# A recurrent block and an expert layer on one core: gate taken ahead of the decay, feed-forward product in halves, a 15-round search, and shared products inside the bias sums

## The chip, the cores and the metric

The kernel runs on one core of a Trainium2 chip. A core has a matrix engine (PE, with its weight loads PEld), a vector engine (DVE), an activation engine (ACT), a general engine (POOL) that also issues indirect DMAs, and a queue engine (SP) that issues the plain DMAs. Each engine runs its own instructions strictly in order; semaphores tie them together. Matrix results go to eight banks of PSUM. The metric is device time in microseconds (us).

## The reference, cut to what matters

```
x_n = layernorm(x)                                  # 4096 tokens of 128 numbers
# part 1: recurrence, 2 sequences x 2048 steps, 16 heads of 8
h = rms_norm(x_n) * ln1;  xx = shift(h) - h
r, k, v, g, w = products of (h + xx * mu_*) ;  g = silu(g)
decay = exp(-exp(w0 + tanh(xw @ wA) @ wB))
o_t = r_t (S + u k_t v_t);   S = decay_t * S + k_t v_t
x1 = x_n + (groupnorm(o) * g) @ Wo
s  = x1 + gelu(rms_norm(x1) * ln2 @ w1) @ w2
# part 2: 16 experts; each takes the 512 tokens with its highest scores
scores = sigmoid(x_n @ gate_w.T)                    # 4096 x 16
for each expert e: ids = top 512 of scores[:, e]
    out[ids] += scores[ids, e] * (down_e(silu(g_e(x)) * up_e(x)) + down_b)
out += shared_down(silu(shared_gate(x_n)) * shared_up(x_n))
result = x + s * silu(out)
```

## The kernel before, in words

The tokens are cut into 8 segments of 512 columns. Everything is fp32, and one product of 128x128 weights with 512 columns is two matmul instructions (two passes). The order of work is written out by hand per engine; nothing is scheduled by a planner.

**Start.** Rows are normalised and turned; `logits` and `scores` give `score`, 128 rows (16 experts x 8 segments) of 512 scores.

**Search.** For each expert the 512th highest score is found bit by bit in 30 rounds. In a round `search_step(j)` on DVE sets one more bit in a candidate threshold (`cand`, L649), counts the scores at or above it (L652), PE adds the 8 segment counts with `segones` (`total`, L1277), and `update` (L640, L643) keeps the bit if the count is at least 512. Between rounds each engine does a piece of other work, chosen by `if j == ...`: the projections and the scan of segment 0, part of those of segment 1, and the shared expert of all segments: `shared_up` (L1249, L1250) on PE, `shared_step` (L1024, L1025) on ACT, `shared_prod` (L465) on POOL, `shared_down` (L1260) on PE into bank pY, and `shared_out` (L1030) on ACT, which parks the result in `xnT`.

**List.** `choose`, `number`, `place` and `turn` give every chosen token its slot, and `onehots(q)` with `list_quarter(q)` (L1310), four quarters, invert that into token numbers per expert. PE does `bias_sum(c)` (L1268, L1270) of eight segments between the quarters: the parked shared result, through an identity product, plus the chosen scores times `down_b`. ACT copies each out (L1036), and SP writes it to `moe_sum` in DRAM. `idx_out` then releases the first `gather`.

**Passes.** Pass p (1 to 8) has eight steps i. Each step is one quarter of an expert (`expert_step`, L1343 and L1344; `silu_step`, L1041, on ACT; `hid_step`, L746, on DVE), two experts per pass. Around the steps stand: `expert_down` (L1353) and `scale_y` (L753), the scan of segment p on DVE (`scan` L557, `column` L566), the projections of segment c = p + 1 with `tanh`, `decay` (L996, L998) and `gate_next` (L960) on ACT and `own` (L1183, L607), the group norm of segment p - 1 (`center_o`, `squares`, `var` L1204, `log_var`, `rstd`, `normalise`, `w_out` L1211), its rms norm (`rms` L1009, `turn_h2` L1219, `h2_out`), and its feed-forward part (`ff1` L1230, `gelu` L1018, `ff2` L1238). The gate's bank is the one that `own` writes, so `own(c)` waits for `gate_next(c)`. POOL gathers the rows of later experts (L448) and adds the results of earlier ones to `moe_sum` (`scatter`, L457); each scatter waits until all earlier ones have landed.

SP's queue in a pass is: `spread_v(p+1)` (L362 and L365, the second one moving 2 MB), `load_expert` of the pass's second expert (L354, L356), `reload_x`, `load_expert` of the next pass's first expert. `load_expert(e)` waits for `y_made` of expert e - 2, and an expert's first step waits for both halves of its weights.

**End.** After the last scatter has landed SP loads `moe_sum` again, ACT takes the silu, DVE multiplies and adds, and SP stores.

## Time and profile before

| what | us |
|---|---|
| median of 3 runs (567.38 to 568.19) | 567.56 |
| the profiled execution's own time | 568.85 |
| its span, first to last instruction | 567.0 |
| PE busy / DVE busy in the span | 450.0 / 400.8 |
| ACT busy / POOL busy | 256.9 / 280.2 |
| mean granted TensorE clock | 0.931 of full |

The profile is of one execution. A row of a timeline gives start, duration, engine, line, operation, and in brackets the idle time before it with the instruction that ended it; "issue" there means that the profile names no releaser. A row of the groups gives the busy time, the mean of one in ns, and the idle time before them. A row of the stretches gives the busy time of each engine in it, then the granted clock as a share of full speed, the share of the DMA engines and GB/s.

### The profile page before, as it was taken

The numbers are of one execution on the slowest core, as the hardware profiler recorded it, in microseconds if no ns is written. First come the engines' busy times: TensorE is split into PE (matmuls) and PEld (weight loads), VectorE is DVE, ScalarE is ACT, GpSimd is POOL, SyncE is SP. The second block draws the span as 40 slices with busy tenths as digits, with TensorE's granted clock in tenths as the row PEclk, the third lists the DMA queues.
The fourth block names the chain that finished last, engine by engine and source line by source line (L and its number), as shares of the span: only waits on it lengthen the run. The fifth ranks groups of instructions, "written<-read, shape, count | busy, mean of one in ns | idle before, by whom it ended". The sixth has DMA issues, their size and how long they took to land.

```text
span 567.0 us, 6287 instructions
## 1 busy us (share of the span) xinstructions
PE 450.0 (79%) x2106; PEld 263.0 (46%) x2106; DVE 400.8 (71%) x799; ACT 256.9 (45%) x396; POOL 280.2 (49%) x205
## 2 busy tenths in 40 slices
PE   1868778776746889987988998998799899999900
PEld 1443435444532444653753554374365455566600
DVE  7587999988953696596689579659757847725106
ACT  3484443231113465536456455542745555546403
POOL 4960852440029663657277185455717627623340
PEclk9977999998897798998999999899899999999965
DMA  8206760000251831762483193176238304332238
GB/s 224 70 1 151 202 149 0 1 2 19 75 178 50 190 72 25 174 167 36 94 188 79 46 237 83 27 161 176 40 75 206 80 16 105 80 85 33 20 63 251
DMA packets 46784, 55.70 MB, mean 98 GB/s; under 512 B 4832, under 2 KB 39072, under 8 KB 45728
## 3 DMA queue, kind: packets, MB, share of 16 engines
q1 hardware_dynamic: 35488, 46.37, 30.9%
q0 software_dynamic: 11264, 8.92, 10.4%
q8 instruction: 17, 0.28, 0.2%
q14 instruction: 15, 0.12, 0.1%
HBM read 42.43 MB, written 12.85 MB: 97 GB/s over the span
## 4 chain that ended last, share of the span: by engine, by line
PE 59%; ACT 16%; DVE 10%; issue 6%; POOL 5%; DMA 3%; POOLq 0%; SPq 0%; DVEq 0%; ACTq 0%
PE pY L1353 9%; PE pG L1343 8%; PE pU L1344 7%; PE pR L1170 4%; PE pR L1238 4%; PE pO L1196 3%; PE pY L1260 3%; PE pR L1230 2%; PE pG L1249 2%; ACT second L1041 2%; PE pR L1183 2%; PE pU L1250 2%; POOL second L448 2%; ACT L1018 2%; PE pR L1211 2%
## 5 line engine op out<-in xcount | busy, mean ns | idle before, releaser
L457 POOL DMA_INDIRECT moe_sum<-y,idx x64 | 114.9, 1796 | 134.0 <-DVE y L753 119.4
L1041 ACT ACTIVATE second<-pG,ex_bias 128x512 f32<-128x512 f32 x64 | 44.0, 688 | 103.7 <-PE pU L1344 103.6
L557 DVE TENSOR_TENSOR_SCAN state<-dec,state 128x512 f32<-128x512 f32 x64 | 86.3, 1348 | 1.2 <-POOL state L436 1.2
L1343 PE MATMUL pG<-second 128*128 128x512 f32 x128 | 72.5, 650 | 10.8 <-issue 7.0
L746 DVE SCALAR_TENSOR_TENSOR second<-pU,ex_bias,second 128x512 f32<-128x512 f32 x64 | 47.2, 739 | 41.8 <-PE pY L1353 25.9
L1344 PE MATMUL pU<-second 128*128 128x512 f32 x128 | 67.3, 608 | 0.0
L1353 PEld LDWEIGHTS pY<-second 128*128 128x128 f32 x512 | 59.6, 192 | 7.2 <-issue 6.7
L448 POOL DMA_INDIRECT second<-row_table,idx x32 | 38.1, 1190 | 45.1 <-DVE idx L737 36.1
L1353 PE MATMUL pY<-second 128*128 128x128 f32 x512 | 59.8, 275 | 0.0
L566 DVE TENSOR_TENSOR rs<-r,state 128x512 f32<-128x512 f32 x64 | 47.6, 744 | 0.2
L465 POOL TENSOR_TENSOR second<-second 128x512 f32<-128x512 f32 x16 | 20.7, 1298 | 42.3 <-ACT second L1025 42.3
L1343 PEld LDWEIGHTS pG<-second 128*128 128x128 f32 x128 | 22.7, 204 | 40.2 <-issue 32.9
L1344 PEld LDWEIGHTS pU<-second 128*128 128x128 f32 x128 | 25.6, 200 | 33.5 <-issue 33.5
L448 POOL DMA_INDIRECT tmp<-row_table,idx x32 | 35.9, 1121 | 9.3 <-issue 9.3
L1230 PE MATMUL pR<-h2T,w_f 128*128 128x512 f32 x64 | 30.9, 605 | 7.8 <-ACT gl L1018 7.8
L549 DVE SCALAR_TENSOR_TENSOR mix<-xx,vec,hT 128x512 f32<-128x512 f32 x40 | 30.5, 777 | 8.4 <-POOL xx L428 8.4
L1170 PE MATMUL pR<-mix,w_rkvg 128*128 128x512 f32 x64 | 35.8, 660 | 0.0
L1024 ACT ACTIVATE second<-pG 128x512 f32<-128x512 f32 x16 | 9.6, 597 | 48.7 <-PE pY L1260 32.6
L1238 PEld LDWEIGHTS pR<-w_f,gl 128*128 128x128 f32 x256 | 29.8, 192 | 3.8 <-issue 3.8
L582 DVE TENSOR_TENSOR state<-state,k_sb 128x512 f32<-128x512 f32 x48 | 31.1, 689 | 0.1
L1238 PE MATMUL pR<-w_f,gl 128*128 128x128 f32 x256 | 29.9, 275 | 0.0
L594 DVE TENSOR_TENSOR cv<-pO,cv 128x512 f32<-128x512 f32 x8 | 5.5, 689 | 34.3 <-PE pO L1196 34.3
(168 smaller groups left out, 799.1 us busy)
## 6 DMA issues: line engine op xcount, KB each, us to landing
state<-v_dram SPq DMA_DIRECT2D x8, 2048.0 KB, 12.6
second<-in_ex_gu SPq DMA_DIRECT2D x16, 512.0 KB, 3.2
second<-in_ex_dn SPq DMA_DIRECT2D x16, 256.0 KB, 3.5
row_table<-xa SPq DMA_DIRECT2D x8, 288.0 KB, 8.5
state<-in_x SPq DMA_DIRECT2D x4, 512.0 KB, 5.7
v_dram<-v_sb SPq DMA_DIRECT2D x8, 256.0 KB
moe_sum<-y SPq DMA_DIRECT2D x8, 256.0 KB, 2.3
xa<-in_x SPq DMA_DIRECT2D x8, 256.0 KB, 14.4
```

The costliest lines, as they stand in the source:

```text
L448: G.indirect_dma_start(xg[e % EP][:, q, :], None, rows[:, :], bass.IndirectOffsetOnAxis(ap=idx[:, e * NB + q:e * NB + q + 1], axis=0)).the ...
L457: G.indirect_dma_start(moe_sum[:, :], bass.IndirectOffsetOnAxis(ap=idx[:, e * NB + q:e * NB + q + 1], axis=0), y[:, e % 2, q, :], None, co ...
L557: V.tensor_tensor_scan(kvS[:, i, 1:SEG + 1], dec[c % 2], kvS[:, i, 1:SEG + 1], kvS[:, i, 0:1], ALU.mult, ALU.add).then_inc(scan_done, 1)
L566: V.tensor_tensor(rs[:, i % NRS, :], r_sb[c % 2], kvS[:, i, 0:SEG], ALU.mult).then_inc(rs_ready, 1)
L746: V.scalar_tensor_tensor(hid[:, f, :], pU[f % 2][:, :], ex_bias[:, 1, e * NF + f:e * NF + f + 1], sg[:, f % 2, :], ALU.add, ALU.mult).then ...
L1041: A.activation(sg[:, f % 2, :], pG[f % 2][:, :], ACT.Silu, bias=ex_bias[:, 0, e * NF + f:e * NF + f + 1]).then_inc(sg_ready, 1)
L1170: X.matmul(o[0:LORA, :] if name == "A" else o[:, :], w, mix[:, m, :], start=True, stop=True).then_inc(made[name], 1)
L1230: X.matmul(pR[F_BANK[f]][:, :], w_f1[:, f * P:(f + 1) * P], h2T[:, :], start=True, stop=True).then_inc(made["F"], 1)
L1238: ins = X.matmul(pR[BANK["FO"]][:, b * P:(b + 1) * P], gl[:, f, b * P:(b + 1) * P], w_f2[:, f, :], start=(f == 0), stop=(f == NF - 1))
L1343: X.matmul(pG[f % 2][:, :], wx[:, e % 2, 0, f * P:(f + 1) * P], rhs, start=True, stop=True)
L1344: X.matmul(pU[f % 2][:, :], wx[:, e % 2, 1, f * P:(f + 1) * P], rhs, start=True, stop=True).then_inc(gu_made, 1)
L1353: ins = X.matmul(pY[:, b * P:(b + 1) * P], hid[:, f, b * P:(b + 1) * P], wx[:, e % 2, 2, f * P:(f + 1) * P], start=(f == 0), stop=(f == NF ...
```

## The change

Seven things change at once.

1. **Search in 15 rounds.** A round now tries three thresholds and settles two bits. The 30 bits of a score are split by `scores` into a high part (8 rounds) and 14 low bits (7 rounds), both as exact floats (four more whole-row instructions, and one more in round 8). DVE counts for the first threshold, ACT for the other two with `Sign` and its accumulator output (`signs`), PE adds three columns at once, and `narrow` moves the base. The other work keeps its slots: round r stands in slot 2r.
2. **Shared expert.** The product goes to its own place (`shared_hid`: `gl`, and `xnT` for the later segments), not over its input. `shared_up` starts in slot 7 and goes on through the search, one per round, so four of sixteen come between the small steps behind it. Segments 0 to 3 keep `shared_down` and `shared_out`; for 4 to 7 the down product is accumulated straight in the bank of `bias_sum`, without the identity product. Two of the eight bias sums move behind `spread_list`, the last into bank pG[1].
3. **Expert weights** have a semaphore for each half. `load_gu` waits for the first products of expert e - 2 (`gu_made`) and stands ahead of `spread_v`.
4. **Pass, ACT.** `gate_next(c)` stands ahead of `decay(c)`, and `h2_out` ahead of the silu of step 6.
5. **Pass, PE.** `ff1` and `gelu` are cut in halves: two quarters in step 7, two behind the next pass's first step. `center_o` stands ahead of the V projection.
6. **Pass, DVE.** In step 7 `own` and the column stand ahead of `hid_step`.
7. **End.** The last `expert_down` stands ahead of the last `ff1` and `ff2`, goes to two banks, and is scaled and scattered block by block (`scale_last`).

```diff
+LOW = 14
+ROUNDS = 15
+HIGH_ROUNDS = 8
+NWORK = 2 * ROUNDS
@@ SP
+                def load_gu(e):
+                    if e >= 2:
+                        after(sp, gu_made, (e - 1) * NF)
+                    sp.dma_start(wx[:, e % 2, 0:2, :], d["ex_gu"][e:e + 1]
+                def load_dn(e):
                     if e >= 2:
                         after(sp, y_made, e - 1)
...
+                    if p >= 2:
+                        load_gu(e0 + 1)
                     if p + 1 < NSEG:
                         spread_v(p + 1)
                     if p >= 2:
-                        load_expert(e0 + 1)
-                    if p >= 2:
+                        load_dn(e0 + 1)
                         reload_x(p - 2)
@@ DVE
+                def narrow(r):
+                    v.wait_ge(total_ready, r)
+                    link.step(V.tensor_scalar(met[:, :], pU[1][:, 0:3], -6.0 * CAP - 1.0, 0.0, ALU.is_ge, ALU.add,
+                                              accum_out=passed[:, :]))
+                    link.step(V.tensor_scalar(base[:, r % 2:r % 2 + 1], passed[:, :], -UNITS[r - 1],
+                                              base[:, (r - 1) % 2:(r - 1) % 2 + 1], ALU.mult, ALU.add))
+                def search_round(r):
+                    if r:
+                        narrow(r)
...
+                    V.tensor_scalar(thr[:, :], steps[:, r, :], now, None, ALU.add).then_inc(thr_ready, 1)
+                    v.wait_ge(thr_ready, r + 1)
+                    V.tensor_scalar(gt, eq, thr[:, 0:1], -0.5 * SEG - 1.5 * P - 0.0625, ALU.is_le, ALU.add,
                                     accum_out=cnt[:, 0:1]).then_inc(count_ready, 1)
@@ ACT
+                def signs(r):
+                    act.wait_ge(thr_ready, r + 1)
+                    for i in (1, 2):
+                        ins = A.activation(junk.bitcast(F16)[:, (i - 1) * SEG:i * SEG], eq, ACT.Sign, scale=-1.0, bias=thr[:, i:i + 1],
+                                           accum_out=cnt[:, i:i + 1])
+                    ins.then_inc(signs_counted, 1)
@@ PE
                 def bias_sum(c):
...
+                    if c < EARLY:
+                        X.matmul(bank[:, :], ident[:, :], xnT[:, c, :], start=True, stop=False)
+                    else:
+                        pe.wait_ge(shared_hid_ready, 2 * c + 2)
                     for b in range(NB):
...
+                        if c >= EARLY:
+                            for f in range(2):
+                                X.matmul(bank[:, b * P:(b + 1) * P], shared_hid(c, f)[:, b * P:(b + 1) * P],
+                                         sh_dn[:, f, :], start=(f == 0), stop=False)
...
+                def total(r):
+                    pe.wait_ge(count_ready, r + 1)
+                    pe.wait_ge(signs_counted, r + 1)
+                    X.matmul(pU[1][:, 0:3], segones[:, :], cnt[:, 0:3], start=True, stop=True).then_inc(total_ready, 1)
```

**ACT, steps 5 to 7 of a pass** (`dec` is the decay, `g` the gate, `h2T` the turned rms rows, `gl` the gelu, `second<-pG` the silu of an expert step, `second<-pY` the turned rows of an expert). Before:

```order
L1009 ACTIVATE gl<-x,ms 128x128 x4
L996 ACT_TABLE_LOAD
L996 ACTIVATE dec<-pR,vec 128x512
L998 ACTIVATE dec<-dec 128x512
L960 ACT_TABLE_LOAD
L960 ACTIVATE g<-pR 128x512
L1041 ACTIVATE second<-pG,ex_bias 128x512
L1046 ACTIVATE second<-pY 128x512
L960 ACTIVATE h2T<-pR,vec 128x512
```

The same place now:

```order
L1065 ACTIVATE gl<-x,ms 128x128 x4
L1016 ACTIVATE g<-pR 128x512
L1052 ACT_TABLE_LOAD
L1052 ACTIVATE dec<-pR,vec 128x512
L1054 ACTIVATE dec<-dec 128x512
L1016 ACTIVATE h2T<-pR,vec 128x512
L1099 ACT_TABLE_LOAD
L1099 ACTIVATE second<-pG,ex_bias 128x512
L1104 ACTIVATE second<-pY 128x512
```

The gate moved from behind two table loads and two exponentials to directly behind the rms rows, and the second load now stands ahead of the silu of step 6, behind `h2T`. The number of table loads in the program is the same.

**PE, from step 7 of a pass into the next** (`second` are expert operands, `pR<-h2T` is `ff1`, `pO<-rs` is `add_o`, `pO<-cv` is `center_o`). Before:

```order
L1343 MATMUL pG<-second 128x512
L1344 MATMUL pU<-second 128x512
L1230 MATMUL pR<-h2T,w_f 128x512 x4
L1196 MATMUL pO<-rs,selv 32x512 x4
L1343 MATMUL pG<-second 128x512
L1344 MATMUL pU<-second 128x512
L1170 MATMUL pR<-mix,w_rkvg 128x512
L1188 MATMUL pO<-cv,center 128x512
L1353 MATMUL pY<-second 128x128 x16
```

Now:

```order
L1431 MATMUL pG<-second 128x512
L1432 MATMUL pU<-second 128x512
L1307 MATMUL pR<-h2T,w_f 128x512 x2
L1273 MATMUL pO<-rs,selv 32x512 x4
L1431 MATMUL pG<-second 128x512
L1432 MATMUL pU<-second 128x512
L1307 MATMUL pR<-h2T,w_f 128x512 x2
L1265 MATMUL pO<-cv,center 128x512
L1247 MATMUL pR<-mix,w_rkvg 128x512
L1443 MATMUL pY<-second 128x128 x16
```

The second half of `ff1` moved behind `add_o` and one expert step.

**PE, the end of the program** (names as above; `pR<-w_f,gl` is `ff2`, `pR<-ident,gl` is `turn_h2`). Before:

```order
L1219 MATMUL pR<-ident,gl 128x128 x4
L1343 MATMUL pG<-second 128x512
L1344 MATMUL pU<-second 128x512
L1230 MATMUL pR<-h2T,w_f 128x512 x4
L1343 MATMUL pG<-second 128x512
L1344 MATMUL pU<-second 128x512
L1238 MATMUL pR<-w_f,gl 128x128 x16
L1353 MATMUL pY<-second 128x128 x16
```

Now:

```order
L1431 MATMUL pG<-second 128x512
L1432 MATMUL pU<-second 128x512
L1431 MATMUL pG<-second 128x512
L1432 MATMUL pU<-second 128x512
L1443 MATMUL pY<-second 128x128 x8
L1443 MATMUL pO<-second 128x128 x8
L1307 MATMUL pR<-h2T,w_f 128x512 x4
L1315 MATMUL pR<-w_f,gl 128x128 x16
```

The last two expert steps and the last down product moved ahead of the feed-forward products.

## Rows read from the trace of the kernel before

**Rows 1.** Stretches: search, pass 2, passes 2 to 6; us, busy per engine, clock, DMA.

```profile
33.00:130.00 97.00, 75.30 (x311) 43.69 (x312) 86.81 (x205) 40.21 (x71) 46.81 (x38) 0.94 0.31 74
222.00:270.20 48.20, 43.47 (x195) 24.49 (x191) 36.51 (x63) 25.36 (x37) 27.30 (x18) 0.96 0.49 111
222.00:461.30 239.30, 215.68 (x955) 121.42 (x951) 178.97 (x310) 126.80 (x181) 132.49 (x88) 0.97 0.49 112
```

**Rows 2.** Groups by line: the four DVE instructions of a search round.

```profile
L652 DVE TENSOR_SCALAR_CACHE_REDUCE tmp<-score,cand 128x512 f32<-128x512 f32 x30 | 22.4, 746 | 1.1
L643 DVE TENSOR_TENSOR cur<-cur,kept 128x1 f32<-128x1 f32 x30 | 11.4, 379 | 1.0
L649 DVE TENSOR_TENSOR cand<-cur,bits 128x1 int32<-128x1 int32 x30 | 9.8, 326 | 1.0
L640 DVE SCALAR_TENSOR_TENSOR kept<-pU,cand 128x1 f32<-128x1 f32 x30 | 4.4, 147 | 5.6 <-PE pU L1277 5.0
```

**Rows 3.** Timeline of PE in the search and at the list's end.

```profile
94.86 2.05 PE L1260 MATMUL pY<-sh_dn,second 128*128 128x128 f32 x16
98.18 1.10 PE L1249 MATMUL pG<-xnT,sh_gu 128*128 128x512 f32 x2 [1.15 <-ACT second L1025]
161.35 1.10 PE L1310 MATMUL pU<-second 128*128 128x64 f16 x32
```

**Rows 4.** Groups by line: ACT, one whole-row activation from SBUF, and table loads.

```profile
L998 ACT ACTIVATE dec<-dec 128x512 f32<-128x512 f32 x8 | 5.0, 630 | 0.3
L960 ACT ACT_TABLE_LOAD x15 | 19.2, 1283 | 0.3
```

**Rows 5.** Timeline of DVE: first and last count, and the list.

```profile
33.41 0.75 DVE L652 TENSOR_SCALAR_CACHE_REDUCE tmp<-score,cand 128x512 f32<-128x512 f32 x1
122.08 0.75 DVE L652 TENSOR_SCALAR_CACHE_REDUCE tmp<-score,cand 128x512 f32<-128x512 f32 x1
136.16 0.69 DVE L695 CAST tmp<-pG 128x512 int32<-128x512 f32 x1
155.24 1.22 DVE L720 TENSOR_TENSOR second<-second,tokval 128x2048 f16<-128x2048 f16 x1
```

**Rows 6.** Who waited for whom: PE in passes 2 to 6; us, times, longest.

```profile
PE pR L1183 <- ACT g L960: 11.3, 5, 2.3
PE pG L1343 <- issue: 7.0, 5, 1.9
PE pR L1230 <- ACT gl L1018: 4.9, 5, 1.0
```

**Rows 7.** Timeline of pass 2: gate on ACT, own product on PE.

```profile
258.95 0.60 ACT L960 ACTIVATE g<-pR 128x512 f32<-128x512 f32 x1
259.60 1.84 PE L1183 MATMUL pR<-ruk,headones 128*128 128x512 f32 x2 [2.25 <-ACT g L960]
```

**Rows 8.** Timeline of SP's queue in pass 3.

```profile
278.78 0.34 SPq L354 DMA_DIRECT2D second<-in_ex_gu  x1
```

**Rows 9.** Timeline of DVE and PE: the loop from one group norm to the next.

```profile
240.10 0.75 DVE L746 SCALAR_TENSOR_TENSOR second<-pU,ex_bias,second 128x512 f32<-128x512 f32 x1 [0.46 <-ACT second L1041]
262.09 0.69 DVE L566 TENSOR_TENSOR rs<-r,state 128x512 f32<-128x512 f32 x1
269.17 1.06 PE L1196 MATMUL pO<-rs,selv 128*32 128x512 f32 x8
282.56 1.02 PE L1204 MATMUL pR<-og,headmean 128*128 128x512 f32 x2
288.29 0.75 DVE L746 SCALAR_TENSOR_TENSOR second<-pU,ex_bias,second 128x512 f32<-128x512 f32 x1 [0.46 <-ACT second L1041]
```

**Rows 10.** Chain of waits: landing of the last but one expert's scatter.

```profile
529.16 3.25 DMA moe_sum<-y,idx
```

**Rows 11.** Timeline of the end: last down product, last expert's first scatter.

```profile
535.48 3.74 PE L1353 MATMUL pY<-second 128*128 128x128 f32 x32
540.22 1.55 POOL L457 DMA_INDIRECT moe_sum<-y,idx  x1 [9.52 <-DVE y L753]
```

301 lines of the change are left out of this document (186 added, 115 removed).

## The prediction

> **What bounds the kernel now.** I read the busy times by stretch first. In the search (33 to 130 us) DVE is busy 86.8 of 97.0 us and PE 75.3, ACT only 40.2 [rows 1]: DVE sets the pace. In a pass PE is busy 43.5 of 48.2 us, DVE 36.5, ACT 25.4, POOL 27.3 [rows 1]: PE sets the pace there, and what it doesn't work it waits. The list of waits for passes 2 to 6 names three, once each in every pass: 11.3 us in all for the gate on ACT, 7.0 with no releaser, 4.9 for a gelu [rows 6]. At the end the last scatter starts at 540.22, after POOL idled 9.52 us for the last scaling [rows 11]. So four places are priced: search and list, passes, and end.
>
> **Search, DVE.** The four instructions of a round took 22.4 + 11.4 + 9.8 + 4.4 = 48.0 us in 30 rounds [rows 2]. A new round has one count (0.75, the same form) and three tiny ones. Their nearest rows are 0.15 (L640) and 0.33 to 0.38 (L649, L643) [rows 2]; I take 0.16, since each has one tensor input as L640 has one in SBUF. 15 rounds cost 15 x (0.75 + 3 x 0.16) = 18.5 us. Preparing the scores adds four whole-row instructions and round 8 one, at most 5 x 0.75 = 3.7. DVE is relieved of 48.0 - 18.5 - 3.7 = 25.8 us and keeps 61 of the 86.8.
>
> What makes L643 slower than L640? Both are one column wide, 379 and 147 ns on average [rows 2]; L643 reads two SBUF tensors, L640 one and one from PSUM. The Trainium skill, "SBUF — State Buffer", section "Who interferes with whom", says that a DVE instruction with two SBUF inputs waits for a GpSimd instruction that reads SBUF, that a plain tensor_scalar may in its two-port form, and that the form with an accumulator doesn't. By it `met` and the count stay flat. Were `base` and `thr` to pay as L643 does, the rounds would take 15 x 2 x 0.2 = 6 us more, and the total would be 523 instead of 517.
>
> **Search, PE and ACT.** PE loses 15 totals, four down products (2.05 each) and four of the sixteen pairs of up products from this stretch [rows 3]; it keeps about 75 - 4 - 8 - 8 = 55 us. ACT gains 30 sign rows. No row shows ACT with an accumulator output: the lower bound is the plain row, 0.63 [rows 4], the upper one adds an instruction like the smallest DVE one each, 0.15 [rows 2], 4.5 us in all. I take 0.63, 19 us, so ACT is at 59. No engine is full any more, and the chain decides: total, three small DVE steps, two signs, total. In a steady round DVE does count, product and scan (0.75 + 0.8 + 1.3), then the small steps 0.5, the signs 1.2 and the total 0.3 follow: some 3.6 us with hops partly covered. Where a down product stands in the round, PE needs 0.3 + 2.0 + 1.9 = 4.2. The mean is 3.9 us, against 2 x 3.06 = 6.1 before ((122.08 - 33.41) / 29 per bit round [rows 5]). But the first nine rounds hold waits that the round now inherits: ACT is in order, and `take_v`, `tanh`, `decay` and `take_k` stand in front of a round's signs, each waiting for a product that PE does behind the last total. Laying the instructions out by their row lengths gives totals at 36, 43, 48, 53, 63, 67, 74, 79, 83 and 90 us, then five of 3.9: the last total at 110, against 123.5. Gain 13.5 us. I keep 5 to 18 as bounds: all rounds at 4.5, or none of the stalls.
>
> **List.** `sums`, `offsets` and the turn now stand behind four pairs of up products; that gives back 1.4 us, and the slots are turned at 124 instead of 136.16 [rows 5]. DVE then needs the same 155.24 + 1.22 - 136.16 = 20.3 us for the quarters, to 144.3. Before, PE was later than that: its last quarter ended at 162.45 [rows 3], 6.0 us behind DVE's 156.46, held by eight bias sums. Now six stand ahead of it, the last of them a little longer (eight more small products, 1 us net), so PE ends some 1.6 us behind DVE, at 146. The list is 16.5 us early; the gathers and the first expert follow, since gather and POOL's other work between keep their lengths. The two bias sums and their writes now run beside the gather. DVE still waits for them before it scans segment 1; that takes its slack of some 8 us, and I subtract 0.5. **Search and list: -16 us, bounds -8 to -22.**
>
> **Passes.** The gate needed two loads of 1.28 and two exponentials first [rows 4]; now only the rms rows. It is taken 3.9 us earlier, before PE reaches `own`. The 2.3 us are gone, and with them the slow product: 1.84 us against 1.02 of such a pair elsewhere [rows 7, 9], and about 0.6 in the next. The wait without a name is for weights: the second expert's `load_gu` was issued at 278.78, behind the 2 MB spread [rows 8]; ahead of it, it lands long before. Its 7.0 us are 1.4 a pass. The gelu's 1.0 us is covered by `add_o` and an expert step. Together (11.3 + 7.0 + 4.9) / 5 + 1.4 for the slow products = 6.0 us a pass. The mean pass took 239.3 / 5 = 47.9 [rows 1], so 41.9 would be left: PE without a pause.
>
> What is late next is a loop through all engines. DVE works from the hidden product at 240.10 to the column at 262.09 + 0.69, 22.7 us, of which 0.6 was a wait for `own`; from `add_o` at 269.17 to the end of `var` at 283.5 PE does 14.3, plus the second half of `ff1`, 1.7; from there to the next such hidden product (288.29), through Ln, Exp and three loads, 4.8 [rows 9]. Sum 22.1 + 16.0 + 4.8 = 42.9. I take 43.2 against 47.9: **five passes give 23.5 us**, bounds 10 (one 2 us wait comes back in each) and 30 (PE never waits). Moving `h2_out` ahead of the silu of step 6 delays that silu by some 2 us; its hidden product has an expert step and `ff1` as cover. Pass 1 has gate and gelu wait but no weight wait, -3.5; pass 7 the gelu wait, -1.
>
> **End.** The last down product can start when its hidden product is there, at 529 instead of 535.48, and ends at 532.5. The scatter must wait for the one before, landed at 529.16 + 3.25 = 532.4 [rows 10], and starts 7.6 us before 540.22 [rows 11]. `ff1` and `ff2`, now behind, end at 541 beside the scatters (5.6 of issue and 3.3 of landing, to 541.5) and are used only after the reload. **-7.5 us.** If `ff2` came later than the reload, 1 or 2 of it would be lost.
>
> **Sum.** 16 + 3.5 + 23.5 + 1 + 7.5 = 51.5. Against the profiled execution's own 568.85 (span 567.0, 1.85 around it) that is 517.3; the median lies 1.3 below that execution, and I say 517.
>
> **Rivals.**
> - *The pass finds another wait.* POOL's scatters, or DVE's 36 us in order, leave 46 us a pass: 14 us given back, 531. For it: DVE would be busy 85% of 43 us. Chance 0.17.
> - *The search is a longer chain*: 0.7 us more in each round for accumulator and hops, 10 us, 527. For it: every round crosses three engines in order. Chance 0.15.
> - *All goes better*: a pass near 41.9 and a search without stalls, 506. Chance 0.11.
> - *PE falls to its low clock.* The granted clock is 0.94 in the search [rows 1] and the pair at 259.60 took 1.84 behind a wait [rows 7]; PE's share in the search falls, and at the low level its 55 us there would be 110 - a round of 7.8 us. Half of the rounds at that level cost about 28 us: 545. The Trainium skill ("TensorE: Matmul & The Clock Gate", section "HAM oscillation — how this bites in real kernels") has it that gaps put the engine back to half clock. Against it: the gaps here are 1 to 2 us, as those of before were. Chance 0.04.
> - *Slower than before.* `h2_out` waits on ACT for a product that stands behind `own` and the decay on PE, and silu, hidden product and the next expert step wait behind it. I have it 2 us late under about 4 us of cover; the gains of the whole change are eaten from 12 us late in each of six passes, which would give 575. Nothing in the rows is that long. Chance 0.03.
>
> **How the numbers follow.** The forecast, 517, has 0.50. From 502 to 537 stand the forecast, the first three rivals and their unknown prices, save a tail of a few hundredths on each side; the clock case and the slower one are left out. A run of this kernel can tell 0.2%, about 1.1 us, from no change. Faster 0.96, same 0.01, slower 0.03.
>
> **What would show it.** A last total near 110 us; rounds of 3.6 to 4.2 us behind the ninth; the last list quarter at 146; in passes 2 to 6 no PE wait for gate, gelu or weights and a length of 43.2 us; the last expert's first scatter directly on the landing of the one before. It is wrong if signs take more than 0.75 us each, if ACT or DVE shows a new wait of over 1 us in each pass, or if the granted clock in the search falls under 0.85.

## The result, and the profile after

| what | before | after |
|---|---|---|
| median, us | 567.47 (4 runs, 567.35 to 568.19) | 527.31 (4 runs, 525.46 to 528.57) |
| profiled execution, us | 568.85 | 527.0 |
| its span, us | 567.0 | 525.2 |
| PE / DVE busy in the span, us | 450.0 / 400.8 | 439.3 / 389.2 |
| ACT / POOL busy, us | 256.9 / 280.2 | 274.4 / 281.5 |
| mean granted clock | 0.931 | 0.943 |

The ratio is 0.9287, 95% interval 0.9258 to 0.9316: 7.1% faster. The forecast was 517 us (502 to 537). The time lies in the range, but 10 us above the forecast, so terms of some 10 us together were too good. In the experiments one run of the sums-first kernel (1137.12 us) and one of the kernel before in each set but the last (595 to 706 us) were in a slower state: the ratios leave them out, the medians do not, and without its slow run the sums-first kernel has 523.94 us instead of 524.32.

Where it went is read best from two marks that both kernels have, the first half of `add_o` in the middle of pass 1 and of pass 7. Timeline of PE, kernel before:

```profile
195.43 1.07 PE L1196 MATMUL pO<-rs,selv 128*32 128x512 f32 x8
479.24 1.71 PE L1196 MATMUL pO<-rs,selv 128*32 128x512 f32 x8
```

Timeline of PE, changed kernel:

```profile
192.25 1.06 PE L1273 MATMUL pO<-rs,selv 128*32 128x512 f32 x8
446.85 1.71 PE L1273 MATMUL pO<-rs,selv 128*32 128x512 f32 x8
```

| stretch | before | after | gain | forecast |
|---|---|---|---|---|
| start to the middle of pass 1 | 195.43 | 192.25 | 3.2 | 16 |
| middle of pass 1 to middle of pass 7 | 283.81 | 254.60 | 29.2 | 28 (3.5 + 23.5 + 1) |
| middle of pass 7 to the end | 87.76 | 78.35 | 9.4 | 7.5 |

(The first mark lies inside pass 1, so a little of the 28 belongs to the first line.) Passes and end did what was forecast or more. The whole miss lies ahead of the middle of pass 1.

**Search.** Stretches of the changed kernel: search, and passes 2 to 6; columns as in [rows 1].

```profile
33.00:116.40 83.40, 59.93 (x203) 31.34 (x202) 56.71 (x139) 53.24 (x117) 37.91 (x30) 0.84 0.36 86
212.70:428.20 215.50, 211.47 (x953) 119.21 (x954) 184.26 (x313) 125.76 (x181) 131.62 (x89) 1.00 0.54 124
```

No engine is full in the search, as forecast, but its last total stands at 116.05 and not at 110, and the granted clock there is 0.84 where [rows 1] had 0.94. Timeline of PE and DVE around the tenth total, and the last one:

```profile
92.71 0.36 PE L1364 MATMUL pU<-cnt,segones 128*128 128x3 f32 x2 [2.24 <-ACT tmp L1117]
97.37 1.94 PE L1273 MATMUL pO<-rs,selv 128*32 128x512 f32 x8
99.24 0.59 PE L1364 MATMUL pU<-cnt,segones 128*128 128x3 f32 x2
99.44 1.12 DVE L598 TENSOR_TENSOR rs<-r,state 128x512 f32<-128x512 f32 x1 [4.86 <-PE pO L1273]
116.05 0.35 PE L1364 MATMUL pU<-cnt,segones 128*128 128x3 f32 x2
```

From 92.71 a round takes 6.5 us and the next 5.7: DVE waits 4.86 us for `add_o` of segment 0, which stands on PE behind a pair of up products, and the count of the next round stands on DVE behind that wait. The parts of a round, groups by line in the search (DVE, then ACT):

```profile
L689 DVE TENSOR_SCALAR_CACHE_REDUCE tmp<-tmp,thr 128x512 f32<-128x512 f32 x15 | 11.2, 746 | 0.5
L687 DVE TENSOR_SCALAR thr<-steps,base 128x3 f32<-128x3 f32 x15 | 7.4, 495 | 0.5
L676 DVE TENSOR_SCALAR base<-passed,base 128x1 f32<-128x1 f32 x15 | 3.2, 214 | 0.5
L1117 ACT ACTIVATE tmp<-tmp,thr 128x512 f16<-128x512 f32 x30 | 21.3, 716 | 11.2 <-DVE thr L687 11.2
L1117 ACT ACTIVATION_READ_ACCUMULATOR tmp<-tmp,thr 128x1 f32 x30 | 5.8, 193 | 0.0
```

The count costs what it did (746 ns, [rows 2]). A sign takes 716 ns, and a second instruction reads its accumulator, 193 ns. L687, which sets the three thresholds, takes 227 ns at its shortest and up to 1090 beside one of POOL's products; timeline of POOL and DVE:

```profile
105.88 1.27 POOL L497 TENSOR_TENSOR gl<-second 128x512 f32<-128x512 f32 x1 [5.86 <-ACT second L1082]
106.35 0.82 DVE L687 TENSOR_SCALAR thr<-steps,base 128x3 f32<-128x3 f32 x1
```

It ends at 107.17, 0.02 us behind POOL's product.

**List.** Timeline of DVE and PE, changed kernel:

```profile
122.51 0.28 PE L1369 MATMUL pU<-cnt,segones 128*128 128x2 f32 x2
123.05 0.16 DVE L706 TENSOR_SCALAR lim<-pU 128x1 f32<-128x1 f32 x1 [2.52 <-PE pU L1370]
124.23 1.64 DVE L709 TENSOR_TENSOR tmp<-tmp 128x512 f32<-128x512 f32 x1
127.83 1.76 DVE L713 SCALAR_TENSOR_TENSOR tmp<-tmp 128x512 f32<-128x512 f32 x1
133.29 0.68 DVE L732 CAST tmp<-pR 128x512 int32<-128x512 f32 x1
155.56 1.10 PE L1398 MATMUL pU<-second 128*128 128x64 f16 x32
```

The slots are turned at 133.29 (before 136.16, [rows 5]) and the last list quarter starts at 155.56 (before 161.35, [rows 3]).

**Entry of pass 1.** Timeline of DVE and PE:

```profile
166.12 0.63 PE L1422 MATMUL pY<-ident,second 128*128 128x128 f32 x4 [1.90 <-DMA second<-row_table,idx]
167.85 1.29 DVE L589 TENSOR_TENSOR_SCAN state<-dec,state 128x512 f32<-128x512 f32 x1 [8.70 <-issue]
172.53 5.73 DVE L589 TENSOR_TENSOR_SCAN state<-dec,state 128x512 f32<-128x512 f32 x1
182.68 2.08 PE L1431 MATMUL pG<-second 128*128 128x512 f32 x2 [4.09 <-DVE second L784]
```

DVE has the list out at 159.2 and then stands for 8.70 us with no releaser named: this is the wait for the eight `moe_sum` writes. The third scan behind that wait runs beside three POOL products and takes 5.73 us where the others take 1.3. PE's second expert step starts at 182.68, against 185.98 before.

**Passes.** Waits of PE from 212.7 to 428.2 us, which are passes 2 to 6 of the changed kernel and answer to [rows 6]:

```profile
PE pO L1273 <- DVE rs L598: 1.9, 3, 1.1
PE pY L1443 <- DVE second L784: 1.6, 4, 0.4
```

The three waits of [rows 6] are gone. Passes 2 to 6 take 215.5 / 5 = 43.1 us each; PE is busy 98% of that, idle 4.0 us in all, with the full clock.

**End.** Timeline of PE and POOL, and a line of the chain of waits; they answer to [rows 10, 11]:

```profile
495.39 2.02 PE L1443 MATMUL pY<-second 128*128 128x128 f32 x16 [1.61 <-issue]
499.06 1.55 POOL L485 DMA_INDIRECT moe_sum<-y,idx  x1 [1.98 <-DMA moe_sum<-y,idx]
495.54 3.25 DMA moe_sum<-y,idx
```

The last expert's first scatter starts on the landing of the one before (495.54 + 3.25 = 498.79), as forecast.

### The profile page after: what moved, and what is told of

It is laid out like the page before. It is cut to its first block, busy times and chain, and to the rows that moved or that the text cites. A ratio compares the mean times of both kernels' runs of the same rounds, so it can differ in the third digit from the quotient of the medians.

```text
span 525.2 us, 6252 instructions
## 1 busy us (share of the span) xinstructions
PE 439.3 (84%) x2068; PEld 254.8 (49%) x2068; DVE 389.2 (74%) x750; ACT 274.4 (52%) x452; POOL 281.5 (54%) x205
## 4 chain that ended last, share of the span: by engine, by line
PE 56%; DVE 25%; ACT 8%; issue 5%; DMA 3%; POOL 1%; POOLq 0%; DVEq 0%; SPq 0%; ACTq 0%
PE pY L1443 8%; PE pG L1431 7%; PE pU L1432 6%; PE pR L1247 5%; DVE state L589 5%; PE pR L1315 5%; PE pR L1307 4%; DVE rs L598 3%; ACT tmp L1117 3%; PE pO L1273 3%; DVE mix L581 2%; PE pG L1326 2%; PE pU L1327 2%; PE pY L1478 2%; DVE state L614 2%
## 5 line engine op out<-in xcount | busy, mean ns | idle before, releaser
L589 DVE TENSOR_TENSOR_SCAN state<-dec,state 128x512 f32<-128x512 f32 x64 | 94.1, 1470 | 9.9 <-issue 8.7
L784 DVE SCALAR_TENSOR_TENSOR second<-pU,ex_bias,second 128x512 f32<-128x512 f32 x64 | 47.3, 740 | 35.0 <-PE pY L1443 25.2
L1431 PE MATMUL pG<-second 128*128 128x512 f32 x128 | 69.4, 625 | 4.2 <-DVE second L784 4.1
L1443 PEld LDWEIGHTS pY<-second 128*128 128x128 f32 x496 | 57.5, 192 | 12.6 <-issue 7.4
L1443 PE MATMUL pY<-second 128*128 128x128 f32 x496 | 58.5, 276 | 3.2 <-issue 1.6
L473 POOL DMA_INDIRECT second<-row_table,idx x32 | 36.3, 1136 | 32.5 <-DVE idx L775 23.4
L598 DVE TENSOR_TENSOR rs<-r,state 128x512 f32<-128x512 f32 x64 | 45.3, 707 | 5.5 <-PE pO L1273 4.9
L473 POOL DMA_INDIRECT tmp<-row_table,idx x32 | 37.4, 1170 | 9.3 <-issue 9.0
L497 POOL TENSOR_TENSOR gl<-second 128x512 f32<-128x512 f32 x12 | 16.3, 1359 | 36.3 <-ACT second L1082 31.8
L1075 ACT ACTIVATE gl<-pR 128x512 f32<-128x512 f32 x32 | 18.4, 596 | 22.1 <-PE pR L1307 22.0
L1117 ACT ACTIVATE tmp<-tmp,thr 128x512 f16<-128x512 f32 x30 | 21.3, 716 | 11.2 <-DVE thr L687 11.2
## 6 DMA issues: line engine op xcount, KB each, us to landing
state<-v_dram SPq DMA_DIRECT2D x8, 2048.0 KB, 12.8
```

The costliest lines, as they stand in the source:

```text
L473: G.indirect_dma_start(xg[e % EP][:, q, :], None, rows[:, :], bass.IndirectOffsetOnAxis(ap=idx[:, e * NB + q:e * NB + q + 1], axis=0)).the ...
L589: V.tensor_tensor_scan(kvS[:, i, 1:SEG + 1], dec[c % 2], kvS[:, i, 1:SEG + 1], kvS[:, i, 0:1], ALU.mult, ALU.add).then_inc(scan_done, 1)
L598: V.tensor_tensor(rs[:, i % NRS, :], r_sb[c % 2], kvS[:, i, 0:SEG], ALU.mult).then_inc(rs_ready, 1)
L784: V.scalar_tensor_tensor(hid[:, f, :], pU[f % 2][:, :], ex_bias[:, 1, e * NF + f:e * NF + f + 1], sg[:, f % 2, :], ALU.add, ALU.mult).then ...
L1431: X.matmul(pG[f % 2][:, :], wx[:, e % 2, 0, f * P:(f + 1) * P], rhs, start=True, stop=True)
L1443: ins = X.matmul(half[:, b * P:(b + 1) * P], hid[:, f, b * P:(b + 1) * P], wx[:, e % 2, 2, f * P:(f + 1) * P], start=(f == 0), stop=(f == ...
```

## The experiments

All ratios are to the kernel before, which ran on the same chip in the same rounds; the changed kernel has 0.9287 (0.9258 to 0.9316). The runs stand on four chips, and the kernel before alone spans 565.5 to 573.8 us on them, so differences of a few us between medians are read with the traces beside them. "The middle of pass 1" is the first mark above, and "the list's end" is the end of the last list quarter on PE.

### First group: what the search, the list and the entry lost

**Late wait.** DVE's wait for the `moe_sum` writes stands where `y` is first overwritten.

```diff
                 idx_out()
-                for t in sum_set:
-                    v.wait_ge(t, 16 * NSEG // 2)
...
+                        if n == NF:
+                            for t in sum_set:
+                                v.wait_ge(t, 16 * NSEG // 2)
                         if f == 1 and e:
                             scale_y(e - 1)
```

> The changed kernel, with one edit on DVE: the wait for the eight moe_sum writes moves from behind the list to just ahead of the first scaling in step 5 of pass 1. In the changed kernel DVE ends the list at 159.2 us and then idles 8.70 us until 167.85; the scan at 172.53, beside three POOL products, takes 5.73 us; the hidden product starts at 181.88 behind it and PE's second expert step at 182.68 after 4.09 us of waiting. Theory A (this wait cost the entry of pass 1 most of what the list had won): the scans run from 159.4 us, no scan stands beside those POOL products, the hidden product follows POOL's difference (done at 177.2) and the mix behind it at about 178, PE's step at 178.6; the kernel is 3 to 4 us faster than the changed one, ratio to the kernel before 0.922 against 0.929. Theory B (gathers and POOL set the entry, as they did before): the step stays within 1 us of 182.68, ratio 0.928 to 0.930.

Measured: 520.94 us (517.88 to 523.58), ratio 0.9156 (0.9103 to 0.9209). Timeline of DVE and PE:

```profile
159.12 1.27 DVE L589 TENSOR_TENSOR_SCAN state<-dec,state 128x512 f32<-128x512 f32 x1
170.03 1.09 PE L1423 MATMUL pY<-ident,second 128*128 128x128 f32 x4 [5.76 <-DMA second<-row_table,idx]
178.74 0.75 DVE L581 SCALAR_TENSOR_TENSOR mix<-xx,vec,hT 128x512 f32<-128x512 f32 x1 [8.38 <-POOL xx L453]
180.21 1.13 PE L1432 MATMUL pG<-second 128*128 128x512 f32 x2 [1.10 <-DVE second L784]
```

The scans run from 159.12, and the second expert step comes 2.5 us earlier, now with products of 1.13 instead of 2.08 us. The profiled span is 4.5 us shorter, the median 6.4. Theory A holds, though the step came at 180.2 and not at 178.6: the gathered rows were turned 3.9 us later than in the changed kernel (170.03 against 166.12), which no theory had. That was taken up at the end.

**Early add_o.** The product stands directly behind the tenth total.

```diff
                         total(r)
+                    if j == 19:
+                        add_o(0, 0)
...
-                    if j == 19:
-                        add_o(0, 0)
```

> The changed kernel, with one edit on PE: the first half of add_o for segment 0 stands directly behind the tenth total, ahead of the pair of up products of that slot. In the changed kernel DVE waits 4.86 us at 99.4 us for this product, and rounds 10 and 11 take 6.5 and 5.7 us where later ones take 3.2 to 4.0. Theory A (a misplaced product costs the search part of the missing gain): the wait falls under 1 us, the last total moves from 116.1 to about 112.5, and 3 to 4 us of that reach the end, ratio 0.922. Theory B (PE's own work and its low clock near 94 to 99 us set these two rounds, and the list's other waits take up the rest): the last total moves by under 1 us, ratio 0.927 to 0.930.

Measured: 521.9 us (518.62 to 522.99), ratio 0.9168 (0.9119 to 0.9217). The totals, timeline of PE, and the wait on DVE:

```profile
93.07 0.35 PE L1364 MATMUL pU<-cnt,segones 128*128 128x3 f32 x2 [2.24 <-ACT tmp L1117]
95.42 0.69 DVE L598 TENSOR_TENSOR rs<-r,state 128x512 f32<-128x512 f32 x1 [0.48 <-PE pO L1273]
97.81 0.28 PE L1364 MATMUL pU<-cnt,segones 128*128 128x3 f32 x2
112.14 0.35 PE L1364 MATMUL pU<-cnt,segones 128*128 128x3 f32 x2
```

Theory A: the wait is 0.48, the last total 112.14 for an expected 112.5. More reaches the end than expected, 5.1 us of span for 3 to 4; the second expert step is 3.6 us earlier, the middle of pass 1 5.0, and what adds the rest between them was not traced. From the tenth total on a round now takes (112.14 - 93.07) / 5 = 3.8 us, which is the 3.9 of the prediction.

**Sums first.** `sums`, `offsets` and the turn stand one pair of up products earlier.

```diff
-                shared_up(6, 0)
                 sums()
                 add_o(0, 1)
-                shared_up(6, 1)
+                shared_up(6, 0)
                 offsets()
-                shared_up(7, 0)
+                shared_up(6, 1)
                 turn_slots()
+                shared_up(7, 0)
                 shared_up(7, 1)
```

> The changed kernel, with one edit on PE: sums, offsets and the turn of the slots each stand one pair of shared up products earlier. In the changed kernel DVE has its counts at 119.9 us, but sums start at 122.51 behind two pairs that each wait over 1 us for ACT, and DVE waits 2.52 us. Theory A (these pairs are on the path of the list): sums start near 120.1, the slots are turned at 130 instead of 133.29, the last list quarter starts at 152.5 instead of 155.56; ratio 0.923 to 0.925. Theory B (the last pair now behind the turn brings POOL's last products beside the one-hot rows, and slows these by what is won): the slots are turned earlier, but the last quarter moves by under 1 us, ratio 0.928 to 0.930.

Measured: 524.32 us, ratio 0.9212 (0.9162 to 0.9262); the interval touches that of the changed kernel, so the gain rests on the trace. From the last total (116.84) the slots are turned in 13.6 us (130.43), against 17.2 in the changed kernel, but the rest of the list takes 25.2 instead of 23.4. Both theories are half right: 3.6 us won, half of it given back beside POOL's products, which now fall later; 1.8 us are left at the list's end, counted from the last total, and 1.8 at the middle of pass 1 and in the span.

**Products cut.** The last four of POOL's shared products are 8 columns wide; the hidden rows of segments 6 and 7 are otherwise left uncomputed.

```diff
+                    w = SEG if 2 * n + f < 12 else 8
-                    G.tensor_tensor(shared_hid(n, f), shs[:, f, :], shu[:, f, :], ALU.mult).then_inc(shared_hid_ready, 1)
+                    G.tensor_tensor(shared_hid(n, f)[:, 0:w], shs[:, f, 0:w], shu[:, f, 0:w],
+                                    ALU.mult).then_inc(shared_hid_ready, 1)
```

> The changed kernel with POOL's last four shared products cut from 512 to 8 columns; the rest of the shared hidden rows of segments 6 and 7 is left uncomputed, so their part of the output is wrong, and the time is that of the list without POOL beside it. In the changed kernel four DVE steps of the list stand beside these products: 1.64 us (L709), 1.76 (L713), 2.46 for two mixes (L581), 1.49 (L736), against 0.68, 0.75, 1.41 and 0.41 for the same forms elsewhere, 4.1 us more in all. Theory A (POOL's products stretch them): these rows fall back, the slots are turned 3 to 4 us earlier than 133.29, the last list quarter starts near 152, ratio 0.921 to 0.924. Theory B (the time of these steps is their own or PE holds the list anyway): the last quarter moves by under 1 us, ratio 0.927 to 0.930.

Measured: 520.24 us, ratio 0.9170 (0.9125 to 0.9216). Timeline of DVE and PE:

```profile
123.21 0.69 DVE L711 TENSOR_TENSOR tmp<-tmp 128x512 f32<-128x512 f32 x1
125.86 0.68 DVE L715 SCALAR_TENSOR_TENSOR tmp<-tmp 128x512 f32<-128x512 f32 x1
129.36 0.68 DVE L734 CAST tmp<-pR 128x512 int32<-128x512 f32 x1
149.71 1.11 PE L1400 MATMUL pU<-second 128*128 128x64 f16 x32 [0.33 <-DVE second L760]
```

The same two rows that took 1.64 and 1.76 us take 0.69 and 0.68. From the last total (115.03) to the list's end (150.82) it is 35.8 us; the prediction had 36, the changed kernel has 40.6. So what the list lost is POOL's work beside DVE's, 4.8 us. The end gains more, 6.8 us of span: 1.0 is an earlier last total, which the edit doesn't explain, and 1.0 comes between the second expert step (176.87) and the middle of pass 1 and was not traced. Theory A, with more than it expected: the last quarter starts at 149.71 and not near 152.

The Trainium skill ("SBUF — State Buffer", section "Who interferes with whom") says that a DVE instruction with two SBUF inputs contends with a GpSimd instruction that reads SBUF, that a plain copy, cast or tensor_scalar in a two-port form contends with GpSimd too (the one that issues first blocks the other), and that the form with an accumulator does not. The rows agree with that: L709 and L713 fell when the products went, the plain L687 ended with POOL's product, and the counts stayed at 746 ns through the whole search. L676, plain but one column wide, never left 212 to 216 ns, so the form alone doesn't tell.

### Second group: what each part of the pass and the end is worth

Each run undoes one part of the changed kernel.

**Weights behind the spread.**

```diff
-                    if p >= 2:
-                        load_gu(e0 + 1)
                     if p + 1 < NSEG:
                         spread_v(p + 1)
                     if p >= 2:
+                        load_gu(e0 + 1)
                         load_dn(e0 + 1)
```

> The changed kernel with one part undone: the gate and up weights of a pass's second expert are loaded behind the 2 MB spread again. Theory A (the prediction's term): the wait without a name comes back at its old size, 1.4 us in each of passes 2 to 6, 7 to 8 us in all, ratio 0.942. Theory B (the transfer keeps its length while the pass became 4.8 us shorter, so PE reaches the expert's first step earlier and waits longer): 2.5 to 4 us a pass, 13 to 20 us in all, ratio 0.952 to 0.964. Theory C (the loop through DVE covers it): under 0.5 us a pass, ratio under 0.933.

**Gate behind the decay.**

```diff
                             if i == 5:
-                                gate_next(c)
                                 decay(c)
+                                gate_next(c)
```

> The changed kernel with one part undone: in step 5 of passes 1 to 6 the gate stands behind the decay's table load and two exponentials again. The order of the gelu halves, of the weights and of h2_out stays. Theory A (the prediction's term): the wait of own's product for the gate comes back at 2.3 us, and with it slow products behind it, about 3 us in each of six passes, 16 to 20 us in all, ratio 0.957 to 0.964. Theory B (DVE's loop is the bound now and covers part of a PE wait): under 1.5 us a pass, ratio under 0.945.

**Feed-forward product whole.**

```diff
-                            if p >= 2:
-                                ff1(fin - 1, 1)
                             center_o(fin)
...
                             ff1(fin, 0, (taken["C"], c + 1) if going else (taken["WO"], p))
+                            ff1(fin, 1)
                             add_o(p, 1)
```

> The changed kernel with one part undone: the feed-forward product and its gelu are whole again in step 7, ahead of add_o. Theory A (the prediction's term): the wait of the third quarter for the first gelu comes back at 1.0 us a pass and add_o comes 1.7 us later in the loop, 1 to 1.5 us a pass, 6 to 10 us in all, ratio 0.940 to 0.946. Theory B (PE does the same work in either order, and in the changed kernel it waits 0.4 to 1.1 us for DVE ahead of add_o's last product, which this order hides): 0 to 0.5 us a pass, ratio 0.927 to 0.933.

**Feed-forward ahead of the last down product.**

```diff
                 pe.wait_ge(taken["O"], NSEG)
-                expert_down(E - 1)
                 ff1(last, 0, (taken["WO"], NSEG))
                 ff1(last, 1)
                 ff2(last)
+                expert_down(E - 1)
```

> The changed kernel with one part undone: the last feed-forward products stand ahead of the last down product again, on PE and on DVE; the scaling stays block by block. In the changed kernel the last down product starts at 495.39 us, and the last expert's first scatter at 499.06, on the landing of the one before. Theory A (the prediction's term): ff1 with gelus and ff2, 8 to 9 us of PE, stand ahead, the first scatter starts at 506 to 507, 7 to 8 us later, ratio 0.941 to 0.943. Theory B (the landing of the earlier scatters sets the end in either order): under 1 us, ratio under 0.931.

Measured; the middle columns come from the profiled executions, by the two marks:

| undone | median | ratio (95%) | passes 1 to 7, us over 254.60 | end, us over 78.35 |
|---|---|---|---|---|
| weights | 531.96 | 0.9346 (0.9298 to 0.9395) | 5.2 | 0.5 |
| gate | 537.11 | 0.9469 (0.9443 to 0.9494) | 10.5 | -0.2 |
| halves | 539.49 | 0.9494 (0.9464 to 0.9523) | 12.8 | 1.2 |
| last down | 533.5 | 0.9378 (0.9337 to 0.9420) | -0.1 | 6.9 |

Waits of PE in passes 2 to 6, of the runs without early weights, early gate and halves, in this order:

```profile
PE pG L1430 <- issue: 8.6, 5, 2.1
```

```profile
PE pR L1260 <- ACT g L1016: 11.2, 5, 2.3
```

```profile
PE pR L1304 <- ACT gl L1075: 12.0, 5, 2.4
```

And timeline of the last run, PE and POOL:

```profile
503.62 1.95 PE L1443 MATMUL pY<-second 128*128 128x128 f32 x16
506.78 1.55 POOL L485 DMA_INDIRECT moe_sum<-y,idx  x1 [8.95 <-DVE y L802]
```

*Weights*: the old wait is back and somewhat longer, 8.6 us in five passes where it was 7.0, and costs 5.2. The time, 4.7 us over the changed kernel (by ratio 3.3, and the intervals overlap), lies between theories A and C; the wait does not grow to the 2.5 to 4 us a pass of theory B. *Gate*: the wait is back at its old 2.3 us, but a pass costs 10.5 / 6 = 1.75 us: between the theories; the time (0.947) lies between both expectations. While PE waits for the gate, DVE goes on, and the 0.4 to 1.1 us that PE waits ahead of `add_o` in three of the five passes of the changed kernel are gone. *Halves*: I had expected a gelu wait of 1.0 us as before and it is 2.4. With the gate early PE comes to the feed-forward product sooner, and ACT, with the decay and two table loads still ahead of the gelu, does not; that much is read from the order and was not tried by itself. Theory A's mechanism holds, its size was too small. *Last down*: theory A, 7.7 us later at the first scatter (506.78 against 499.06) and 6.9 at the end.

The three parts of the pass add up: 5.2 + 10.5 + 12.8 = 28.5 us, against 29.2 won. That does not show that they are independent. Each was taken away from the full set, and two of the waits grew in other company (gelu 1.0 to 2.4, weights 7.0 to 8.6 in five passes); what each would win when added alone to the kernel before was not run. Nor was any run made without `h2_out` ahead of the silu, `center_o` ahead of V, or `own` ahead of `hid_step`, nor one with the search in 30 rounds or the shared products outside the bias sums.

### Third group: a version that beats both

**Three waits, and three waits with the difference.** The first has the late wait, the early `add_o` and the sums first. The second also moves POOL's difference for segment 3 ahead of the gather of the second expert's rows:

```diff
                 kv(1, 4)
+                diff(3)
                 gather(1, 0, 1, 2, 3)
...
-                    if p + 2 < NSEG:
+                    if 1 < p < NSEG - 2:
                         diff(p + 2)
```

> The changed kernel with the late wait for the moe_sum writes, add_o behind the tenth total and sums one pair earlier, without the move of POOL's difference. With that move the four edits gave a second expert step at 166.8 us on PE and 516.8 us of median. Theory A (the difference is the next thing DVE waits for, 8.38 us in the run with the late wait alone): the hidden product comes behind POOL's second gather and three products, PE's second expert step at about 170 to 171, 3 to 4 us later; 519 to 521 us, ratio 0.914 to 0.917. Theory B (the landing of the first gather sets the entry): the step stays within 1 us of 166.8 and the time within 1 us of 516.8, ratio 0.909 to 0.912.

> The changed kernel with four edits: the wait for the moe_sum writes late, add_o behind the tenth total, sums one pair earlier, and POOL's difference for segment 3 ahead of the gather of the second expert (in the run with the late wait, DVE's mix and the hidden product behind it wait 8.38 us for this difference). Alone, the first three gave 6.4, 5.4 and 3.0 us of median against the changed kernel's 527.3. Theory A (they are waits in a row on one path, and the difference gives PE's second expert step 1 to 2 us more): 512 to 515 us, ratio 0.902 to 0.908. Theory B (gathers decide as soon as DVE is early, so that the list's gains end at the landing of the first rows): 517 to 520 us, ratio 0.911 to 0.916.

Measured: 516.83 us (516.61 to 517.12), ratio 0.9099 (0.9059 to 0.9139) without the difference; 516.79 us (513.22 to 519.38), ratio 0.9120 (0.9088 to 0.9152) with it. In the time the two are the same, as theory B of the first text has it; its step, within 1 us of 166.8, did not come, nor did the 170 to 171 of theory A. In the profiles PE's second expert step is at 173.89 and at 166.82 us, but 2.7 us of these 7.1 were there at the last total already (110.84 and 108.10), which the move cannot touch, and 2.6 are the landing of the rows (below). The move of the difference shows at most some 2 us in a trace and nothing in the time; the expected 512 to 515 us were not reached. The three waits give 10.5 us of median together, not the 14.8 of their single gains, but those medians are of different chips. In the traces they nearly add up where they act: the middle of pass 1 comes 5.2, 5.0 and 1.8 us earlier with each alone, 12.0 in all, and 11.5 with the three (180.73 against 192.25). Of these, 1.3 us are given back by the middle of pass 7; with the difference moved it is 3.6 of 17.3. Why the passes take longer behind an earlier entry was not tested.

**Signs first.** On top of the four edits, ACT takes the signs of a round ahead of copies that wait for PE, and DVE the count ahead of `own` of segment 0.

```diff
                         signs(r)
+                        if j == 8:
+                            take_v(1)
+                        if j == 12:
+                            decay(1)
+                        if j == 18:
+                            take_k(1)
```

(The three calls leave slots 7, 11 and 17, and `own(0)` on DVE goes from slot 7 to slot 8.)

> The kernel of the four edits with ACT's and DVE's order changed in the search: V's copy, the decay and K's copy of segment 1 stand behind the signs of the round that follows them, and own of segment 0 behind the count of the fifth threshold set. In the kernel of the four edits the rounds that begin at 52.23, 64.98 and 82.26 us take 9.3, 7.3 and 7.1 us, each with a wait of ACT or DVE for a PE product ahead of the signs or the count; rounds without such a wait take 3.1 to 4.6. Theory A (the search is a chain that inherits these waits, as the prediction laid them out): each of the three rounds falls by 2 to 4 us, the last total moves from 108.1 to about 100, and most of it reaches the end; 508 to 511 us, ratio 0.894 to 0.900. Theory B (PE's products or POOL's products for the scan hold these rounds, and the waits only move to the next round): the last total moves by under 2 us, 515 to 517 us.

Measured: 512.96 us (512.08 to 513.5), ratio 0.9032 (0.8991 to 0.9074). Faster than the four edits in the median, but not for the reason given: the last total moved from 108.10 to 107.01, not to 100, and the middle of pass 1 comes at 176.26, later than the 174.91 of the four edits. The two profiled spans differ by 0.6 us (510.7 and 511.3; the second is of the fastest of its four runs). So the traces do not show where the 3.8 us of median come from. The three rounds fell from 9.3, 7.3 and 7.1 to 7.0, 5.7 and 4.7 us, and the one between them rose from 4.7 to 8.3. Timeline of PE in that round, and its last total:

```profile
75.01 1.77 PE L1328 MATMUL pG<-xnT,sh_gu 128*128 128x512 f32 x2 [1.96 <-ACT second L1084]
76.57 1.91 PE L1329 MATMUL pU<-xnT,sh_gu 128*128 128x512 f32 x2
78.28 0.43 PE L1366 MATMUL pU<-cnt,segones 128*128 128x3 f32 x2
```

The decay now stands ahead of the copies of a shared pair, PE waits 1.96 us for these, and the pair runs at the low clock, 3.4 us where it takes 1.9. For the search theory B describes this better: the wait moved to the next round. The time, below its 515 to 517, it does not explain.

**Weights ahead of the last writes.** On top of that, SP issues the first two experts' weights ahead of the last two `moe_sum` writes.

```diff
                 for c in range(NSEG):
+                    if c == NSEG - 2:
+                        sp.wait_ge(list_ready, 1)
+                        for e in range(2):
+                            load_gu(e)
+                            load_dn(e)
```

> The kernel of the run before (signs first), with one edit on SP: the four loads of the first two experts' weights, 1.5 MB, are issued ahead of the last two moe_sum writes, as soon as the list is ready. Across the profiles PE waits about 2.0 us for the last gathered block where the gather's last issue ended before these loads were issued (changed kernel, products_cut, the four edits) and 5.8 to 6.2 us where it ended after them (late wait alone, three waits, signs first: issue ended 154.77, loads from 154.27, rows turned at 159.42). Theory A (the loads delay the last block's landing): the loads are issued near 146 to 149 us and have landed before the gather's last block is issued; rows are turned at 156.5 to 157 instead of 159.42, PE's second expert step comes 2 to 4 us earlier than 168.90, 509 to 511 us, ratio 0.897 to 0.900. Theory B (the last block's landing is late for another reason, DVE's scans beside POOL's descriptor writing): rows are turned within 0.5 us of 159.4 and the time stays within 1 us of 513.0.

Measured: 510.5 us (509.61 to 512.91), ratio 0.8977 (0.8934 to 0.9019). The profiled execution is the slowest of the five, with its list 1.4 us later than in the run before; counted from the end of the gather's last issue, the rows were turned after 2.2 us instead of 4.6. The second expert step comes at 166.39 for 168.90. Theory A for the landing. In the time the gain is 2.5 us of median with overlapping intervals, and the profiled spans are 511.1 and 510.7, so there it is not shown. This version has the lowest median: 16.8 us below the changed kernel, 10% below the kernel before.

## Why the prediction was right where it was, and where it was not

- **"Last total at 110".** It came at 116.05. Up to the seventh the totals kept to the layout (37.2, 44.3, 48.4, 53.5, 62.9, 66.4, 73.7 for 36, 43, 48, 53, 63, 67, 74), so the stalls were priced well. The eighth came at 81.1 for 79 and the tenth at 92.7 for 90: this round ran at the low clock and took 7.4 us where two other runs took 4.7 at the full one (last section). Then the layout put `add_o` of segment 0 nowhere: 3.9 us, shown by the early `add_o`. "Five rounds of 3.9" behind the tenth held at 3.8 once that was gone. So the misplaced product and one round's clock, 3.9 and 2.7 us, account for the miss of 6. The small steps did cost more than the 0.16 taken: L687 495 ns, L676 214 ns, 5.8 us more in 15 rounds. That is the 6 us that the prediction named for the case that `base` and `thr` pay as L643 did, and nearly all of it is `thr`; the first seven totals were not later for it. A pair of signs with its reads takes 1.5 us (103.26 to 104.78 in the changed kernel) where 1.26 was taken, near the upper bound that was kept.
- **"Slots turned at 124", 14 us behind the last total.** 17.2 us in the changed kernel, 13.6 with the sums first, 14.3 with the products cut. Taking away PE's order or POOL's products each brings this step back by some 3 us, to about the forecast; both together were not tried.
- **"DVE then needs the same 20.3 us", list's end at 146.** DVE needed 21.3 (133.29 to 154.6), and the list's end came 23.4 us behind the turned slots for a forecast 22. With the products cut the whole way from the last total takes 35.8 us for a forecast 36. The working took the durations of a list that has POOL idle beside its later part: in the kernel before, POOL's last shared product ended at 129.1, 7 us ahead of the turned slots of [rows 5]; in the changed kernel the last one ended at 136.0, 2.7 us behind them. The change moved products into that stretch, and no term was kept for them.
- **"DVE still waits for them ... I subtract 0.5".** The wait lasts 8.70 us, and behind it the scans fall beside POOL's products: 4.5 us of span, 6.4 of median. The early `add_o` (5.1 and 5.4) and POOL beside the list (4.8 in the list) are misses of like size, so none of the three stands out.
- **"Five passes give 23.5", 43.2 us each.** 43.1. The sum was right and its shares were not, so that it came out to 0.1 us is in part luck. The gelu was priced at its old wait, 1.0 us a pass, and the halves are worth 12.8 / 6 = 2.1; the gate was priced at 2.3 and slow products, and is worth 1.75. The gelu wait that stands behind the gate's in the same pass was 1.0 us with the gate late and 2.4 with the gate early. The bound is PE as much as DVE's loop (PE is busy 98%, idle 4.0 us in five passes).
- **End, -7.5.** 6.9 for the order of the last products, 9.4 in all from the mark of pass 7 on. First scatter on the landing of the one before, as said.
- **Rivals.** "The search is a longer chain" (527) hit the number by luck: its mechanism, 0.7 us more in every round, did not come (3.8 us a round behind the tenth, once `add_o` was moved). What did were one misplaced product, POOL beside the list, and one wait too early. The clock rival is there in small: 0.84 in the search, below the 0.85 that the prediction gave as a sign of error. With two levels, 0.84 is about a third of that stretch at the low one, an estimate from the granted clock, where the rival had half of the rounds. "Slower" and "the pass finds another wait" did not come. (The sum itself ends at 517.3 for the profiled execution and so at 516 for the median; 517 was said.)

## What to carry to other kernels

When work moves into a stretch, price the stretch again with its new neighbours, not with the rows of the old ones; a list of DVE steps timed beside an idle POOL came out 4.8 us too short once POOL worked. A wait should stand directly ahead of the write that needs it: here it stood one stage early, cost nothing while that stage was late, and cost 4 to 6 us as soon as it was not. And undo parts one by one after a change of many parts: here the sum of the passes was right to 0.1 us while the shares of gelu and gate were wrong.

## What the runs showed of the hardware that I had not expected

**Gathered rows land late behind plain loads.** The time from the end of the gather's fourth issue on POOL to PE's turn of the rows:

| run | fourth issue ends | weights (1.5 MB) issued | rows turned | after |
|---|---|---|---|---|
| changed kernel | 164.44 | 165.29 to 167.25 | 166.12 | 1.7 |
| products cut | 158.61 | 159.47 to 161.49 | 160.39 | 1.8 |
| three waits and difference | 156.88 | 157.76 to 159.72 | 158.65 | 1.8 |
| late wait | 165.84 | 165.34 to 167.29 | 170.03 | 4.2 |
| three waits | 159.53 | 159.02 to 160.98 | 163.90 | 4.4 |
| signs first | 154.77 | 154.27 to 156.24 | 159.42 | 4.6 |
| weights ahead of writes | 156.17 | 147.07 to 148.86 | 158.41 | 2.2 |

Where the loads begin 0.5 us ahead of the end of the fourth issue, the rows are turned some 2.5 us later; where they begin 0.85 us behind it or 9 us ahead of it, they are not. The last row is the test: the loads were moved, and the delay went. DVE's scans beside POOL's descriptors are not the cause: beside them the first issue takes 1.92 us instead of 1.23 and the fourth 1.60 instead of 0.94 in five of these runs, and two of the five turn their rows after 1.8 us (three waits and difference) and 2.2 us (the last). Each row is one profiled execution.

**The clock falls in one execution and not in another.** Timeline of PE, changed kernel, then the same place in the run of the four edits, each with its stretch from 60 to 80 us (the clock is the first figure behind POOL's):

```profile
73.70 0.56 PE L1364 MATMUL pU<-cnt,segones 128*128 128x3 f32 x2 [2.94 <-ACT tmp L1117]
75.97 3.56 PE L1337 MATMUL pY<-sh_dn,gl 128*128 128x128 f32 x16
60.00:80.00 20.00, 14.33 (x42) 7.78 (x41) 15.58 (x28) 14.92 (x30) 16.09 (x10) 0.83 0.55 143
```

```profile
72.25 0.36 PE L1366 MATMUL pU<-cnt,segones 128*128 128x3 f32 x2 [2.94 <-ACT tmp L1119]
73.40 1.95 PE L1339 MATMUL pY<-sh_dn,gl 128*128 128x128 f32 x16
60.00:80.00 20.00, 13.91 (x48) 6.86 (x48) 16.64 (x34) 15.71 (x32) 17.55 (x11) 1.00 0.48 129
```

The same 2.94 us of waiting stand ahead of both, the orders up to there are the same, and one down product runs at the low level (3.56 us, a round of 7.4) and the other at the full one (1.95, a round of 4.7). Of the eleven profiled executions with this order up to there, nine show the low level and two the full one. The Trainium skill ("TensorE: Matmul & The Clock Gate", section "HAM oscillation — how this bites in real kernels") has it that gaps put the engine back to half clock. The slow products here do follow gaps; but the same gap did not always do it, and the price of a gap of this size is a chance of some 2.7 us, not a fixed term.
